# The last batch routed and sent in halves of its tiles, and another timetable for the sends

## The chip, the cores and the metric

The kernel runs on one core of a Trainium2 chip. Its metric is device time in microseconds (us) of one execution; lower is better. Five engines work side by side and meet at semaphores: PE (TensorE, matrix products and transposes), DVE (VectorE), ACT (ScalarE), POOL (GpSimd) and SP (SyncE, which only issues transfers). Each runs its own instructions strictly in the order in which they are written, so an instruction that waits also holds up everything behind it on its engine.

## The reference

Eight batches of 512 tokens with 256 features go through one transformer block whose two normalisations are modulated per batch by a small vector:

```
mod = silu(c) @ wmod                     # six rows per batch: sa, ca, ga, sb, cb, gb
h = layernorm(x) * (1 + ca) + sa
x = x + ga * attention(h)                # 16 heads of 16, band of 64 tokens to either side
h = layernorm(x) * (1 + cb) + sb
scores = sigmoid(h @ gate_w.T)           # 64 experts in 8 groups of 8
chosen = the 8 best experts of the 4 best groups, for each token
pos = how many earlier tokens chose the same expert; a token counts if pos < 256
y = w_down[e] . (silu(w_gate[e] . h) * (w_up[e] . h))
x = x + gb * sum over chosen of weight * y
```

So each token makes eight (expert, position) pairs. The kernel writes its row into eight places of a table of 64 x 256 slots; a row whose position is 256 or more is dropped by a bounds check.

## The kernel before, in words

A batch has four tiles of 128 tokens (T = 4). The program has two stages. The first works through the batches; the second, the expert stage, reads the table and can begin only when every row of every batch has been written, because SP waits for all sends ahead of its first load of slots (the loop over `sent` behind `store_x1(last)`).

**The first stage** is written slot by slot: a batch `now` has 20 slots (`SLOTS`), five for each of four groups of heads, and each engine's `body` emits in each slot the attention work of `now` and, by the table `AT`, steps of its neighbours. In the slots of batch b run: the attention of b; the layernorm and projections of b + 1; for b - 1 the steps whose names begin with c or e: `c_xb` (POOL, bias and residual, L611 and L613), `c_onT` and `c_op` (output projection, PE), `c_x1` and `c_stats` (DVE, L1281 to L1294), `c_rstd` (POOL, four small instructions, L625 to L631), `c_xhat` (ACT, L805), `c_norm` (DVE, L1303), `c_h2T`, `c_lg`, `c_ex` (transposes, router product, exponential), `c_route` (38 dependent steps on DVE in 12 parts, recorded at L1313), `e_cnt` and `e_key` (positions; `dest` at L1404), and `c_xs` (POOL, L619, the residual times its gate, stored by SP).

**The sends.** For b - 2 POOL runs `send` (L642): an indirect DMA for one of 4 x 8 = 32 (tile, choice) pairs, 128 rows each. The table `SEND` says how many are issued in each slot; `send_some` waits for the exponentials of the slot before it issues any. Batches 2 to 7 thus send batches 0 to 5. POOL also does the differences of `a_split` (L596, L599, L604), which cut projected values into bf16 parts, and `a_rstd` (L580 to L586).

**After the last slot** POOL still has batch 6's 32 sends, `c_xb`, `c_rstd` and `c_xs` of batch 7, and batch 7's 32 sends, in this order:

```
c_xb(last)
for i in range(10): send(pre, i)
c_rstd(last); c_xs(last)
for i in range(10, T * K): send(pre, i)
for i in range(T * K): send(last, i)
```

Meanwhile PE, ACT and DVE run batch 7's own chain over all four tiles at once: projection, statistics, (POOL's `c_rstd`), `c_xhat`, `c_norm`, transposes, router product, `c_route`, `e_key`.

In slot 2 of every group DVE's `split_m` writes two small rows `M` (L1258, L1260); PE turns them, ACT copies them to `MT`, and a small DMA puts them into `Qs`, for which the next group's first scores wait.

## Time and profile before

| | us |
|---|---|
| three runs: median (lowest to highest) | 1011.29 (1009.36 to 1011.98) |
| the profiled execution: its own time | 1009.15 |
| its span, first to last instruction | 1007.4 |
| busy: PE 72%, POOL 64%, DVE 54%, ACT 37% | |

The profiled execution lies 2.1 us under the median. Its page cuts the span into 40 slices of 25 us. From the 25th to the 28th slice (about 605 to 705 us) the engines other than POOL are nearly idle and the DMA engines move 2 to 4 tenths of their share or less; that is the stretch between the two stages. A line such as `622.40 0.30 DVE L1294 ... x2` is: start, duration of the merged instructions, engine, line, operation, and in brackets how long the engine stood idle before it and what ended that.

### The profile page before, as it was taken

The page shows a single profiled execution, that of the slowest core. Times are in us where ns is not written, and L with a number is a line of the kernel's source. Part 1 is how long each engine was busy: PE and PEld are TensorE (multiplying, and loading weights), DVE is VectorE, ACT ScalarE, POOL GpSimd, SP SyncE. Part 2 cuts the span into 40 slices and gives each one's busy share as a digit, 9 for nine tenths or more (in the row PEclk, how much of TensorE's full clock was granted, in tenths as well). Part 3 has the DMA queues.
Part 4 walks back from the last instruction along what each step waited for, and adds up shares of the span by engine and source line. Part 5 has one row for each costly group of instructions (what it writes and reads, how often), then busy time and mean ns, then how long its engine had stood idle before and what let it go on. Part 6 is the DMA issues. An engine that isn't in the chain of part 4 may idle for free.

```text
span 1007.4 us, 15482 instructions
## 1 busy us (share of the span) xinstructions
PE 728.0 (72%) x4732; PEld 477.4 (47%) x4732; DVE 543.9 (54%) x1974; ACT 374.6 (37%) x827; POOL 643.7 (64%) x592
## 2 busy tenths in 40 slices
PE   4689998897897878978978765200699988888200
PEld 2345564553554554554554443200588777667100
DVE  3566679768878777778688564520122222222028
ACT  2145654444454544544534331100254333333100
POOL 5106331785886884886885556777388888888630
PEclk9879998987997997998988778555799999999655
DMA  8694987356456545535535349400699998988878
GB/s 300 168 336 168 354 278 221 124 180 222 144 166 228 187 141 169 180 105 157 169 104 191 100 143 269 128 8 4 200 271 272 260 246 162 163 152 177 223 203 333
DMA packets 165133, 191.58 MB, mean 190 GB/s; under 512 B 21497, under 2 KB 146581, under 8 KB 165052
## 3 DMA queue, kind: packets, MB, share of 16 engines
q1 hardware_dynamic: 128636, 134.27, 41.6%
q0 software_dynamic: 30720, 38.03, 18.3%
q10 hardware_dynamic: 5696, 18.30, 5.1%
q8 instruction: 38, 0.62, 0.3%
q14 instruction: 43, 0.35, 0.1%
HBM read 100.77 MB, written 110.67 MB: 210 GB/s over the span
## 4 chain that ended last, share of the span: by engine, by line
PE 35%; issue 18%; DVE 15%; POOL 12%; DMA 11%; ACT 4%; another core or an unknown queue 3%; SPq 2%; POOLq 0%; ACTq 0%; DVEq 0%
DMA acc_d<-ys,xg 8%; POOL acc_d L725 6%; PE stageA L952 5%; PE scores L980 4%; PE outT L1022 4%; PE scoresT L1002 4%; PE scoresT L1181 3%; PE scoresT L1006 3%; DVE junk L1249 3%; POOL slots_d L642 2%; PE stageC L1077 2%; PE stageA L962 2%; PE stageC L1059 1%; PE turns L1032 1%
## 5 line engine op out<-in xcount | busy, mean ns | idle before, releaser
L642 POOL DMA_INDIRECT slots_d<-H,dest x256 | 259.2, 1012 | 116.8 <-issue 64.9
L1249 DVE CUSTOM_DVE_ANT_0 junk<-scores,mask 128x256 bf16<-128x256 f32 x512 | 188.1, 420 | 98.4 <-PE scores L980 90.8
L725 POOL DMA_INDIRECT acc_d<-ys,xg x128 | 198.5, 1550 | 60.9 <-issue 30.2
L779 ACT ACTIVATE PT<-scoresT 128x512 f32<-128x512 f32 (+1 forms) x320 | 153.4, 508 | 155.5 <-PE scoresT L1006 112.8
L1181 PE MATMUL scoresT<-xgT,wgu 128*128 128x256 f32 x512 | 127.5, 393 | 23.7 <-ACT xgT L873 22.0
L1002 PE MATMUL scoresT<-mask,identb 128*128 128x512 bf16 (+1 forms) x320 | 117.0, 366 | 22.0 <-DMA Qs<-MT 12.9
L980 PE MATMUL scores<-Ks,Qs 96*128 96x256 bf16 x512 | 107.5, 295 | 28.1 <-DVE mrowmax L1249 21.9
L1181 PEld LDWEIGHTS scoresT<-xgT,wgu 128*128 128x128 f32 x512 | 96.2, 194 | 48.4 <-ACT xgT L873 32.0
L1006 PE MATMUL scoresT<-Qs,Ks 98*128 98x256 bf16 (+1 forms) x640 | 117.2, 267 | 0.0
L1022 PE MATMUL outT<-PT,Va 128*32 128x256 f32 (+1 forms) x1280 | 95.4, 371 | 2.2 <-ACT PT L779 2.2
L596 POOL TENSOR_TENSOR r<-p,parts 128x512 f32<-128x512 f32 x32 | 39.3, 1228 | 77.3 <-ACT parts L771 75.8
L1006 PEld LDWEIGHTS scoresT<-Qs,Ks 98*128 98x128 bf16 x640 | 67.0, 105 | 42.7 <-issue 13.5
L1532 DVE COPY xgT<-stageA 128x256 f32<-128x256 f32 x32 | 13.6, 425 | 119.6 <-issue 53.0
L952 PE MATMUL stageA<-hT,wqkv 128*128 128x512 f32 x128 | 73.0, 699 | 4.3 <-ACT p L767 2.4
L980 PEld LDWEIGHTS scores<-Ks,Qs 96*128 96x128 bf16 x512 | 45.6, 104 | 40.6 <-DVE mrowmax L1249 27.3
L1169 PE MATMUL scores<-ident,xg 128*128 128x128 f32 x128 | 25.0, 278 | 52.1 <-DMA xg<-slots_d 52.1
L1002 PEld LDWEIGHTS scoresT<-mask,identb 128*128 128x128 bf16 x320 | 33.1, 104 | 49.2 <-issue 19.8
L1532 DVE COPY xgT<-stageC 128x256 f32<-128x256 f32 x32 | 13.6, 425 | 76.2 <-PE stageC L1169 50.9
L873 ACT ACTIVATE xgT<-scores 128x256 f32<-128x256 f32 x64 | 24.7, 386 | 67.5 <-issue 67.5
L962 PE MATMUL stageA<-wqkv,hT 128*128 128x256 f32 x160 | 42.3, 405 | 10.0 <-DVE Va L1232 7.1
L886 ACT ACTIVATE ys<-turns,xg 128x256 f32<-128x256 f32 x64 | 26.9, 471 | 58.9 <-DMA acc_d<-ys,xg 49.4
L886 ACT ACTIVATE ys<-outT,xg 128x256 f32<-128x256 f32 x64 | 26.9, 471 | 56.5 <-DMA acc_d<-ys,xg 49.4
(195 smaller groups left out, 1193.7 us busy)
## 6 DMA issues: line engine op xcount, KB each, us to landing
xg<-slots_d SPq DMA_DIRECT2D x64, 324.0 KB
slots_d<-blank ACTq DMA_DIRECT2D x26, 648.0 KB, 5.3
parts_d<-parts SPq DMA_DIRECT2D x32, 384.0 KB
Qs<-parts_d SPq DMA_DIRECT2D x96, 128.0 KB
Ks<-parts_d SPq DMA_DIRECT2D x90, 128.0 KB
acc_d<-zero SPq DMA_DIRECT2D x32, 272.0 KB
wgu<-L_ffn_w_gate_dram SPq DMA_DIRECT2D x64, 128.0 KB, 2.8
wgu<-L_ffn_w_up_dram SPq DMA_DIRECT2D x64, 128.0 KB, 2.9
```

What stands on the lines that cost most here:

```text
L642: pool.indirect_dma_start(out=slots_d[:, :], in_=H2[bt.par][:, t, :], in_offset=None, out_offset=bass.IndirectOffsetOnAxis(ap=dest[bt.par] ...
L725: pool.indirect_dma_start(out=acc_d[ACC[e]][:, :], in_=ys[e % NY][:, h, :], in_offset=None, out_offset=bass.IndirectOffsetOnAxis(ap=xg[e % ...
L779: sc_.activation(PT[m % NPT][:, :, 0:w], src, ACT.Exp).then_inc(sems["exp"], 1)
L886: sc_.activation(ys[e % NY][:, h, :], yb[:, h * D:(h + 1) * D], ACT.Copy, scale=xg[e % NX][:, h, D + e:D + e + 1]).then_inc(mo["yc"], 1)
L952: last = mm(bA[:, :], wqkv[:, k, f * P:(f + 1) * P], hT[:, k, BAND:BAND + S], start=(k == 0), stop=(k == C - 1))
L962: last = mm(bA[:, i * D:(i + 1) * D], hT[:, k, u * P:(u + 1) * P], wqkv[:, k, 2 * D:3 * D], start=(k == 0), stop=(k == C - 1))
L980: last = mm(bS[n % 2][:, i * 2 * P:(i + 1) * 2 * P], q[0:MROW, h, t * P:(t + 1) * P], kk[0:MROW, h, t * P:(t + 2) * P], start=True, stop=True)
L1002: mm(bST[m % 2][:, 0:2 * (hi - lo)].rearrange("p (h q) -> p h q", h=2), identb[:], half.unsqueeze(1).to_broadcast([P, 2, hi - lo]), start= ...
L1006: last = mm(bST[m % 2][:, i * (hi - lo):(i + 1) * (hi - lo)], kk[0:KROWS, h, u * P:(u + 1) * P], q[0:KROWS, h, lo:hi], start=False, stop=T ...
L1022: last = mm(bO[32 * j:32 * j + 32, lo:hi], Va[bt.par][rows, u, HQ * g + j, :], PT[m % NPT][rows, i, 0:hi - lo], start=(u == 0), stop=(u == ...
L1181: last = mm(bST[par][:, a * CAP:(a + 1) * CAP], wgu[e % NW][:, a, k, :], xgT[par][:, k, :], start=(k == 0), stop=(k == C - 1))
L1249: ins = v.tensor_tensor_reduce(out=junk[:, i, :], in0=bS[n % 2][:, i * 2 * P:(i + 1) * 2 * P], in1=mask[:, edge, :], scale=1.0, scalar=TAK ...
```

## The change

It does four things. (1) `SEND` has other numbers: slots 0 to 4 of a batch issue 1, 1, 1, 1, 1 sends instead of 1, 2, 1, 2, 2, later slots more. (2) In the slots of the last batch a second table, `LAST`, places batch 6's steps one to four slots earlier than `AT` (its key in slot 15 instead of 19), with two PSUM banks in turn; `SEND_LAST` ends batch 5's sends in slot 18, and `SEND_SELF` issues three of batch 6's in slots 18 and 19. (3) The constants of batch 7 are loaded in slot 10 and its `c_xb` runs in slot 13. (4) After the last slot batch 7's statistics, normalisation, transposes, router product, routing, counts and keys run over two tiles at a time; POOL computes the two halves of `c_rstd` among the sends; `c_xs` is gone from POOL, DVE writes the product to `xc` instead; and each half's 16 sends wait for that half's key alone.

```
+LAST = dict(
+    xb=(1,), onT=(2, 2), op=(3, 3), x1=(3, 4), x1_store=(9,), xs=(8,), stats2=(4, 4), c_rstd=(4,), xhat=(5,), norm2=(6, 6),
+    h2T=(7, 7), lg=(8,), route=(8, 9, 9, 10, 10, 11, 11, 12, 13, 13, 14, 14), cnt=(14,), key=(15,), zero=(3,),
+    load_c=(10,), xb_self=(13,),
+)
-SEND = {20: 1, 21: 2, 22: 1, 23: 2, 24: 2, 25: 2, 26: 2, 27: 1, 28: 2, 29: 2, 30: 2, 31: 1, 32: 2, 33: 1, 34: 2,
-        35: 1, 36: 1, 37: 2, 38: 1, 39: 2}
+SEND = {20: 1, 21: 1, 22: 1, 23: 1, 24: 1, 25: 2, 26: 3, 27: 2, 28: 2, 29: 1, 30: 2, 31: 2, 32: 2, 33: 1, 34: 1,
+        35: 2, 36: 2, 37: 1, 38: 2, 39: 2}
+SEND_LAST = {SLOTS + slot: 1 if slot < 5 or slot == 18 else 2 for slot in range(19)}
+SEND_SELF = {18: 1, 19: 2}
+def sends(now, slot):
+    table = SEND if now.b < B - 1 else SEND_LAST
+    return sum(n for s, n in table.items() if s < SLOTS + slot), table.get(SLOTS + slot, 0)
+HALVES = (slice(0, T // 2), slice(T // 2, T))
+HALF_PARTS = [0, 3, 7, 11, 14, 17, 20, 23, 27, 27, 28, 32, 34]
+        PAIR = (bC, bA)
...
             def send(bt, i):
-                if i == 0:
+                if bt.b == B - 1 and i % (T * K // 2) == 0:
+                    half = i // (T * K // 2)
+                    after(pool, "key", bt, 2 * half + 2)
+                    after(pool, "idc", bt, half + 1)
+                    after(pool, "route", bt, HALF_PARTS[-1] * (half + 1))
+                    after(pool, "h2", bt, 2 * half + 2)
+                elif i == 0:
...
+                    if not nxt:
+                        for _ in at("xb_self", slot, now):
+                            c_xb(now)
+                        for i in range(SEND_SELF.get(slot, 0)):
+                            send(prev, sum(n for s, n in SEND_SELF.items() if s < slot) + i)
...
-            c_xb(last)
-            for i in range(10):
+            ready = sum(SEND_SELF.values())
+            for i in range(ready, ready + 6):
                 send(pre, i)
-            c_rstd(last)
-            c_xs(last)
-            for i in range(10, T * K):
+            c_rstd(last, HALVES[0])
+            send(pre, ready + 6)
+            c_rstd(last, HALVES[1], 4)
+            for i in range(ready + 7, T * K):
                 send(pre, i)
             for i in range(T * K):
                 send(last, i)
...
+            half_xhat(0)
+            half_xhat(1)
+            half_h2T(0)
+            half_ex(0)
+            half_h2T(1)
+            half_ex(1)
...
+            half_h2T(0)
             after(pe, "key", last, -1)
-            c_lg(last)
-            e_cnt(last, LATE["cnt"])
+            half_lg(0)
+            half_h2T(1)
+            half_lg(1)
+            half_cnt(0)
+            half_cnt(1)
...
-            c_norm(last, 0)
-            c_norm(last, 1)
-            for k in range(12):
-                c_route(last, k)
-            e_key(last, LATE["cnt"])
+            for half, ts in enumerate(HALVES):
+                c_norm(last, 0, ts, 2 * half)
+                c_norm(last, 1, ts, 2 * half)
+            v.tensor_tensor(xc[:], x1[:], mr[:, 3, :].unsqueeze(1).to_broadcast([P, T, D]), ALU.mult
+                            ).then_inc(sems["xs"], 1)
+            for half, ts in enumerate(HALVES):
+                for k in range(12):
+                    c_route(last, k, ts, HALF_PARTS, half)
+                e_key(last, LATE["cnt"][half], ts, half)
```

The functions `half_xhat`, `half_h2T`, `half_ex` (ACT) and `half_h2T`, `half_lg`, `half_cnt` (PE) are the old steps over `HALVES[half]`; `c_rstd`, `c_norm`, `c_route` and `e_key` take a slice of tiles in the same way, so each of their instructions is issued twice, with half the elements.

**POOL after the last slot.** `H_0` holds the rows of batch 6 and `H_1` those of batches 5 and 7. Before, with batch 5's last sends at the top:

```order
L642 DMA slots_d<-H_1,dest 16384x324 x12
L611 TENSOR_TENSOR gbo<-mr,bo 128x256
L613 TENSOR_TENSOR xc<-xc,gbo 128x1024
L642 DMA slots_d<-H_0,dest 16384x324 x10
L625 TENSOR_SCALAR ve<-mv 128x4
L627 TENSOR_TENSOR rs<-ve,half_c 128x4
L629 TENSOR_SCALAR nmean<-mv 128x4
L631 TENSOR_TENSOR nmean<-nmean,rs 128x4
L619 TENSOR_TENSOR x<-x,mr 128x1024
L642 DMA slots_d<-H_0,dest 16384x324 x22
L642 DMA slots_d<-H_1,dest 16384x324 x32
```

With the change, from `c_xb` in slot 13 on:

```order
L633 TENSOR_TENSOR gbo<-mr,bo 128x256
L635 TENSOR_TENSOR xc<-xc,gbo 128x1024
L670 DMA slots_d<-H_1,dest 16384x324 x9
L670 DMA slots_d<-H_0,dest 16384x324 x9
L647 TENSOR_SCALAR ve<-mv 128x2
L649 TENSOR_TENSOR rs<-ve,half_c 128x2
L651 TENSOR_SCALAR nmean<-mv 128x2
L653 TENSOR_TENSOR nmean<-nmean,rs 128x2
L670 DMA slots_d<-H_0,dest 16384x324
```

Behind these follow the second half's four small instructions, 22 sends of batch 6 and 32 of batch 7. `c_xb` has moved ahead of the last 9 sends of batch 5, `c_xs` is gone, and 9 sends instead of 10 stand between batch 5's last and the first `c_rstd`.

**POOL in slots 1 to 5 of a middle batch** (here batch 5, which sends batch 3 out of `H_1`). Before:

```order
L596 TENSOR_TENSOR r<-p_1,parts 128x512
L599 TENSOR_TENSOR parts<-p_1,parts 128x512
L642 DMA slots_d<-H_1,dest 16384x324
L611 TENSOR_TENSOR gbo<-mr,bo 128x256
L613 TENSOR_TENSOR xc<-xc,gbo 128x1024
L642 DMA slots_d<-H_1,dest 16384x324
L604 TENSOR_TENSOR parts<-r,parts 128x512
L642 DMA slots_d<-H_1,dest 16384x324 x4
L625 TENSOR_SCALAR ve<-mv 128x4
```

With the change:

```order
L618 TENSOR_TENSOR r<-p_1,parts 128x512
L621 TENSOR_TENSOR parts<-p_1,parts 128x512
L633 TENSOR_TENSOR gbo<-mr,bo 128x256
L635 TENSOR_TENSOR xc<-xc,gbo 128x1024
L670 DMA slots_d<-H_1,dest 16384x324
L626 TENSOR_TENSOR parts<-r,parts 128x512
L670 DMA slots_d<-H_1,dest 16384x324 x2
L647 TENSOR_SCALAR ve<-mv 128x4
```

One send fewer stands ahead of `c_xb`, which now follows the second difference directly, and three fewer ahead of `c_rstd`.

## Rows read from the trace of the kernel before

**Rows 1.** Windows, after the last slot: length, then busy us (instructions) by engine.
```profile
611.20:709.50 98.30, 15.35 (x63) 11.83 (x59) 25.51 (x74) 5.45 (x10) 73.27 (x72) 0.55 0.31 90
```
**Rows 2.** Chain of waits in order of time (start, us, what), end of first stage.
```profile
645.87 67.49 issue
```
**Rows 3.** Timeline of POOL, from batch 7's last slot to the last send.
```profile
611.17 0.97 POOL L642 DMA_INDIRECT slots_d<-H,dest  x1 [1.76 <-ACT PT L779]
...
630.30 0.23 POOL L625 TENSOR_SCALAR ve<-mv 128x4 f32<-128x4 f32 x1
...
632.07 0.20 POOL L631 TENSOR_TENSOR nmean<-nmean,rs 128x4 f32<-128x4 f32 x1
634.54 3.38 POOL L619 TENSOR_TENSOR x<-x,mr 128x1024 f32<-128x1024 f32 x1 [2.27 <-ACT H L805]
...
640.26 0.97 POOL L642 DMA_INDIRECT slots_d<-H,dest  x1 [0.30 <-issue]
...
667.65 0.98 POOL L642 DMA_INDIRECT slots_d<-H,dest  x1 [0.30 <-issue]
...
707.36 0.98 POOL L642 DMA_INDIRECT slots_d<-H,dest  x1 [0.30 <-issue]
```
**Rows 4.** Timeline of SP's queue: the first load of the expert stage.
```profile
709.50 7.46 SPq L512 DMA_DIRECT2D xg<-slots_d  x12
```
**Rows 5.** Timeline of DVE after the last slot, batch 7's own chain.
```profile
622.40 0.30 DVE L1294 BATCH_NORM_AGGREGATE mv<-stats 128x2 f32<-128x6 f32 x2
...
645.90 0.58 DVE L1313 TENSOR_SCALAR ex<-ex 128x256 f32<-128x256 f32 x1 [6.90 <-ACT ex L816]
...
665.18 0.18 DVE L1404 TENSOR_SCALAR dest<-near 128x32 uint32<-128x32 f32 x1 [2.76 <-remote]
```
**Rows 6.** Timeline of DVE, slots 2 to 5 of batch 5 (statistics of batch 4).
```profile
407.42 0.98 DVE L1258 TENSOR_SCALAR M<-mrowmax 128x16 bf16<-128x16 f32 x1
408.44 0.18 DVE L1260 SCALAR_TENSOR_TENSOR M<-mrowmax,M 128x16 bf16<-128x16 f32 x1
...
413.63 2.02 DVE L1284 TENSOR_TENSOR x<-x,xc 128x512 f32<-128x512 f32 x1
...
419.78 0.30 DVE L1294 BATCH_NORM_AGGREGATE mv<-stats 128x2 f32<-128x6 f32 x2
```
**Rows 7.** Timeline of POOL, the same slots of batch 5.
```profile
407.19 1.17 POOL L599 TENSOR_TENSOR parts<-p,parts 128x512 bf16<-128x512 f32 x1
...
409.54 0.75 POOL L611 TENSOR_TENSOR gbo<-mr,bo 128x256 f32<-128x256 f32 x1
410.37 2.36 POOL L613 TENSOR_TENSOR xc<-xc,gbo 128x1024 f32<-128x1024 f32 x1
...
413.91 1.18 POOL L604 TENSOR_TENSOR parts<-r,parts 128x512 bf16<-128x512 f32 x1
...
420.54 0.23 POOL L625 TENSOR_SCALAR ve<-mv 128x4 f32<-128x4 f32 x1
```
**Rows 8.** Timeline of ACT, slot 6 of batch 5.
```profile
422.63 2.07 ACT L805 ACTIVATE H<-x,nmean,rs 128x256 f32<-128x256 f32 x4 [4.34 <-POOL nmean L631]
```
**Rows 9.** Timelines of POOL and DVE, slot 2 of batch 1 (no sends yet).
```profile
120.35 2.36 POOL L613 TENSOR_TENSOR xc<-xc,gbo 128x1024 f32<-128x1024 f32 x1
...
122.19 0.55 DVE L1258 TENSOR_SCALAR M<-mrowmax 128x16 bf16<-128x16 f32 x1
122.77 1.08 DVE L1260 SCALAR_TENSOR_TENSOR M<-mrowmax,M 128x16 bf16<-128x16 f32 x1
```
**Rows 10.** Timelines of DVE and POOL, slot 12 of batch 4.
```profile
372.15 2.99 DVE L1258 TENSOR_SCALAR M<-mrowmax 128x16 bf16<-128x16 f32 x1
...
372.75 2.35 POOL L619 TENSOR_TENSOR x<-x,mr 128x1024 f32<-128x1024 f32 x1
```
**Rows 11.** Timeline of ACT in batch 7: waits on nothing the profile can name.
```profile
558.46 0.66 ACT L779 ACTIVATE PT<-scoresT 128x256 f32<-128x256 f32 x2 [4.79 <-remote]
...
582.64 0.60 ACT L811 ACTIVATE onT<-stageC 128x512 f32<-128x512 f32 x1 [6.24 <-remote]
```

More of the change, by code:

```diff
@@ L464, in body @@
                         zero_acc(now)
-                    for _ in at("x1_store", slot) if prev else []:
+                    for _ in at("x1_store", slot, now) if prev else []:
                         store_x1(prev)
@@ L468, in body @@
                         early_w(now, slot)
+                    for _ in at("load_c", slot, now) if not nxt else []:
+                        load_c(now)
             def early_w(now, slot):
@@ L647, in send_some @@
             def send_some(bt, now, slot, part):
-                n = SEND.get(SLOTS + slot, 0)
+                first, n = sends(now, slot)
                 mine = range(0, n, 2) if part == 0 else range(1, n, 2)
@@ L653, in send_some @@
                 for i in mine:
-                    send(bt, SENT_BEFORE[SLOTS + slot] + (i // 2 if part == 0 else (n + 1) // 2 + i // 2))
+                    send(bt, first + (i // 2 if part == 0 else (n + 1) // 2 + i // 2))
             def body(prev, now, nxt):
@@ L660, in body @@
                         a_rstd(bt)
-                    for _ in at("xb", slot) if prev else []:
+                    for _ in at("xb", slot, now) if prev else []:
                         c_xb(prev)
-                    for _ in at("c_rstd", slot) if prev else []:
+                    for _ in at("c_rstd", slot, now) if prev else []:
                         c_rstd(prev)
@@ L668, in body @@
                         a_split(bt, n)
-                    for _ in at("xs", slot) if prev else []:
+                    for _ in at("xs", slot, now) if prev else []:
                         c_xs(prev)
@@ L1043, in c_onT @@
                 after(pe, "on", bt, QUADS)
-                if bank is bC and k == 0:
+                if bank is bA and bt.b == B - 2:
+                    after(pe, "v", batch(B), 0)
+                elif bank is bC and k == 0:
                     after(pe, "key", bt, -1)
@@ L1163, in turn_x @@
                 if e == 1:
-                    after(pe, "key", batch(B - 1), 2)
+                    after(pe, "key", batch(B - 1), 4)
                 need(pe, mo["xTc"], e - 1)
@@ L1375, in c_route @@
-                    v.tensor_copy(Spre[:, 0, :], Spre[:, T, :]).then_inc(sems["pre"], 1)
+                    step(v.tensor_scalar, selb[:, es], rep[:, gr, :].rearrange("p g e -> p (g e)"), TAKEN / 1.5, None, ALU.is_lt)
+                    if ts.start == 0:
+                        v.tensor_copy(Spre[:, 0, :], Spre[:, S // P, :]).then_inc(sems["pre"], 1)
                     after(dve, "route", bt, done[0])
-                    for t in range(T):
+                    for t in range(ts.start, ts.stop):
@@ L1402, in e_key @@
                     v.max(near[:, t, :], key[:, t, :]).then_inc(sems["near"], 1)
-                after(dve, "near", bt, T)
-                v.tensor_scalar(dest[bt.par][:], near[:], -1.0, BEHIND, ALU.mult, ALU.add).then_inc(sems["key"], 1)
+                after(dve, "near", bt, ts.stop)
+                v.tensor_scalar(dest[bt.par][:, ts, :], near[:, ts, :], -1.0, BEHIND, ALU.mult, ALU.add
+                                ).then_inc(sems["key"], 1)
             gg = gates[:, 0].rearrange("b k d -> b (k d)")
@@ L1439, in body @@
                         split_m(*ahead)
-                    for part in at("route", slot) if prev else []:
+                    for part in at("route", slot, now) if prev else []:
                         c_route(prev, part)
-                    for _ in at("key", slot) if prev else []:
+                    for _ in at("key", slot, now) if prev else []:
                         e_key(prev)
```

218 lines of the change are left out of this document (127 added, 91 removed).

## The prediction

> **What bounds the kernel now.** I read the page first: its slices show a stretch between the two stages in which only POOL works. The windows put a number on it [rows 1]: of the 98.3 us after the last slot POOL is busy 73.3, DVE 25.5, PE 15.4. The chain of waits says the same in another way: one piece of 67.5 us called "issue" ends the first stage [rows 2], an engine that waits for nothing visible while it issues one transfer after another. POOL's timeline says which [rows 3]: its sends follow each other from 640.26 to 707.36, the last 32 of them (667.65 to 707.36) every 39.71 / 31 = 1.28 us, and the first load of slots is issued at 709.50 [rows 4]. So the end of the first stage is the end of POOL's list. What stands ahead on that list counts in full; what DVE, PE and ACT do counts only where POOL waits for it.
>
> In the middle batches it is different. There POOL, DVE and ACT meet at the second layernorm. ACT stands idle 4.34 us for POOL's `nmean` [rows 8]; POOL begins `c_rstd` at 420.54 straight behind sends [rows 7], though its input was ready at 419.78 + 0.30 = 420.08 [rows 6].
>
> **The change, part by part.**
>
> *After the last slot.* Before, POOL works through 64 sends there, and waits besides: it reaches `c_rstd` at 630.30, ends it at 632.27, waits for ACT, and leaves `c_xs` at 637.92 [rows 3]; these 7.6 us carry no send. With the change, three of the 64 move into slots 18 and 19, `c_xb` into slot 13, `c_xs` to DVE, and `c_rstd` begins once two tiles have their statistics. In the trace these two are ready at 622.40 + 0.30 = 622.70 [rows 5].
>
> Is POOL there by then? Ahead of `c_rstd` stand batch 5's last send, gated by slot 17's exponentials, and nine of batch 6, the gate of the old last send being that of slot 19. Even if the run of ten began only where that old send does, at 611.17 [rows 3], it would end at 611.2 + 10 x 1.28 = 624.0, 1.3 us late. Begun two slots earlier it waits for DVE. I take 622.8 as the start.
>
> Then: the first `c_rstd` 2.0 (632.27 - 630.30), one send 1.3, the second `c_rstd` 2.0, and the last of 54 sends starts 53 x 1.28 = 67.8 later: 622.8 + 2.0 + 1.3 + 2.0 + 0.2 for gaps + 67.8 = 696.1. Before it started at 707.36: **11.3 us earlier**. The list runs beside DVE's routing for longer now; between 640.26 and 667.65, with the old routing beside it, 21 steps took 27.39 us, or 1.304 each. Twice that excess is 2 x 21 x 0.024 = 1.0 at most. I take 11, with 9.7 to 11.3 from these bounds.
>
> Is batch 7's first key ready? Its sends are due 22 x 1.28 behind the second `c_rstd`, at about 656. The routing of four tiles took 645.90 to 665.36 [rows 5], 19.5 us; half the elements cannot cost more. Before, 13.6 us passed from the end of `c_rstd` to its begin (632.27 to 645.90), with the normalisation of four tiles and a slow `c_xs` beside it. From 624.8 that gives 638.4 and, with nothing halved, a key at 657.9; with both halved 624.8 + 6.8 + 9.7 = 641. The halves share DVE with a product of all tiles, so I take about 646, ten us early. The second key has another 20.5 us (16 sends). Everything DVE, PE and ACT gain or lose by halves lies under the sends: zero, at worst 2 us from the first bound.
>
> *The constants of batch 7.* Their load and `c_xb` (0.7 + 2.4 us of POOL) move under slots in which POOL has two sends for each. Zero.
>
> *The middle batches (2 to 6).* Three sends fewer ahead of `c_rstd` bring POOL there 3.8 us sooner, so it waits for the statistics: 0.4 us at once. Besides, DVE's `x` at L1284 took 2.02 us, and ended half a microsecond behind POOL's L604 (413.91 to 415.09) [rows 6, 7]. With one send fewer ahead, that difference ends 1.3 us sooner and `x` should end about 0.9 sooner. Both together make 1.3.
>
> Against that, `c_xb` now follows L599 directly. DVE's `M` at L1258 began at 407.42 and ended with L599 at 408.4; its second row at L1260 then ran in 0.18, while POOL issued a send [rows 6, 7]. With that send gone, POOL's bias product (0.75) starts just there. Batch 1, which has no sends, shows what follows: `M` ended with `c_xb` (122.71), and the second row was held 1.08 us by the next difference [rows 9]. I take 0.6 us for the second row, about 0.4 on the way to the next group's scores: net **0.9 per batch, 4 us in five batches**. The bounds are 5 x 1.3 = 6.5 gained, and the loss told under the rivals.
>
> The Trainium skill (SBUF — State Buffer, section Who interferes with whom) states that VectorE instructions with two SBUF inputs, or in a two-port mode, and GpSimd instructions reading SBUF exclude each other, and the later one blocks until the first has finished. By that rule alone the second row waits 0.7 us for the bias product, and the sum would be 3.5 us in place of 4.
>
> *Batch 7's slots.* The same steps in other slots; POOL's list is shorter than the time. ACT waits there 4.79 and 6.24 us for nothing the profile can name [rows 11]. Such waits can move with the order or vanish. I take zero and 5 us to either side.
>
> *The expert stage* keeps its 1007.4 - 709.5 = 297.9 us.
>
> Sum: 1009.15 - 11 - 4 = 994 for the profiled execution. It lay 2.1 us under the median of the runs, so about **995** as a time of several runs.
>
> **The rivals.**
>
> 1. *Only the end gains.* The middle batches' wait is moved on: what POOL does not send in slots 0 to 4 it sends later, and another step waits. For it: POOL has hardly any slack there. Against it: `c_rstd` is the step ACT stands still for. 1011 - 11 = about 1000.
>
> 2. *The middle batches gain more.* In batch 4 `M` in slot 12 was held 2.99 us through a send and `c_xs` (372.75 to 375.10) [rows 10]. With `c_xs` about 1.3 us later against DVE, `M` slips ahead of it and something less urgent is held. Two us in each of batches 2, 4 and 6 on top: about 988.
>
> 3. *Slower: DVE's second row loses its port to all of `c_xb`.* Place: slot 2 of batches 2 to 6, L1260, in front of the transpose, copy and small DMA for which the next group's scores wait. Price: if it is passed over between bias product and sum, as `M` was between send and `c_xs` [rows 10], it ends near 411.7 instead of 408.6, 3.1 us, in five batches 15.5. Less 11 from the end that is 4.5 slower, about 1015. It decides above 2.8 us per batch; at 2.2 the change is worth nothing. Against it: in batch 1 `M` did get in behind `c_xb` with a difference queued [rows 9].
>
> 4. *Key late.* DVE's two routings in a row hold POOL before batch 7's sends. By the upper bound 2 us, so about 997; it would need a first key after 656.
>
> 5. *No effect at the end.* If POOL came to the last slot behind its timetable, the extra sends would only shift. Against it: it idles 1.76 us there [rows 3].
>
> **How the numbers follow.** About 0.3% (3 us) is what a measurement can tell from no change. Chances: the forecast 0.53, rival 1 0.16, rival 2 0.14, rival 3 0.12 (half of it slower, most of the rest nothing), rivals 4 and 5 0.05. So faster 0.87, same 0.07, slower 0.06. The range runs from rival 2 with 4 us of batch 7's waits gone, 984, to rival 1 with 5 us more of them, 1005.
>
> **What would show it.** Right, step by step: POOL's `c_rstd` of two tiles starts with DVE's second aggregate and about 54 sends follow without a gap above 0.4 us; the last send starts 11 us sooner against the end of the last slot; `dest` of the first half is written some ten us before POOL needs it; in middle batches ACT's wait at `c_xhat` falls from 4.3 to about 3.5 us and L1284 to under 1.3. Wrong: an idle gap on POOL ahead of batch 7's sends (rival 4); L1260 at 3 us in slot 2 (rival 3); batches of the same length as before with `c_rstd` in time (rival 1).

## The result, and the profile after

The change makes the kernel slower. Ten runs of it beside ten of the kernel before have medians of 1025.30 us (1018.32 to 1027.84) and 1011.87 us (1007.28 to 1017.40). The ratio is 1.0119, with a 95% interval of 1.0086 to 1.0151. The prediction was 995 us.

The profiled execution of the change took 1027.77 us (span 1026.0), 18.6 us more than the one of before. It is longer than nine of the ten runs, so the parts below add up to 18.6 and not to the 13.4 between the medians. PE's first product of a slot marks where a slot begins.

| stretch, us | before | after | difference |
|---|---|---|---|
| start to batch 2 | 180.1 | 179.6 | -0.5 |
| batch 2 | 74.5 | 74.9 | +0.4 |
| batch 3 | 71.5 | 76.8 | +5.3 |
| batch 4 | 74.5 | 77.3 | +2.8 |
| batch 5 | 72.3 | 78.9 | +6.6 |
| batch 6 | 69.0 | 70.6 | +1.6 |
| batch 7, to the begin of its slot 19 | 65.8 | 71.5 | +5.7 |
| slot 19 to the first load of slots | 101.9 | 99.7 | -2.2 |
| expert stage | 297.9 | 296.7 | -1.2 |

So batches 2 to 6 lose 16.7 us where a gain of 4 was forecast, and the end gains 2.2 where 11 were forecast.

**The steps that were meant to get shorter did.** DVE's and ACT's timelines of the change in batch 5 answer to [rows 6, 8]:

```profile
416.53 0.65 DVE L1352 SCALAR_TENSOR_TENSOR M<-mrowmax,M 128x16 bf16<-128x16 f32 x1
...
422.11 0.72 DVE L1376 TENSOR_TENSOR x<-x,xc 128x512 f32<-128x512 f32 x1
...
430.28 2.07 ACT L839 ACTIVATE H<-x,nmean,rs 128x256 f32<-128x256 f32 x4 [3.60 <-POOL nmean L653]
```

ACT's wait for `nmean` is 3.60 instead of 4.34, `x` takes 0.72 instead of 2.02, and the second row of `M` takes 0.65 instead of 0.18. The first and the last are the forecast sizes, and `x` gained a little more than forecast (under 1.3).

**What grew is a wait of DVE.** The view of waits for DVE in batches 2 to 6 of the change (line, what it waited for: us in all, times, longest):

```profile
DVE junk L1341 <- remote: 38.4, 8, 7.3
DVE junk L1341 <- PE scores L1040: 34.3, 38, 3.1
```

The same of the kernel before, where the line is L1249:

```profile
DVE junk L1249 <- PE scores L980: 55.8, 48, 4.8
...
DVE junk L1249 <- remote: 1.1, 1, 1.1
```

This is DVE's first maximum of a slot, which reads PE's score product. Both labels together make 72.7 us in place of 56.9. "Remote" means that the semaphore was updated just before the step starts, but that no instruction which makes this update had ended in the 1.5 us ahead of it. Batch 5 of the change, slots 6 to 9, on POOL, PE, DVE and ACT:

```profile
430.32 1.09 POOL L670 DMA_INDIRECT slots_d<-H,dest  x1 [0.16 <-issue]
...
439.86 0.97 POOL L670 DMA_INDIRECT slots_d<-H,dest  x1 [0.30 <-issue]
440.85 1.17 POOL L618 TENSOR_TENSOR r<-p,parts 128x512 f32<-128x512 f32 x1
...
436.98 0.38 PE L1040 MATMUL scores<-Ks,Qs 96*128 96x256 bf16 x2
...
440.74 0.42 DVE L1341 CUSTOM_DVE_ANT_0 junk<-scores,mask 128x256 bf16<-128x256 f32 x1 [5.87 <-remote]
...
440.70 0.39 ACT L813 ACTIVATE PT<-scoresT 128x256 f32<-128x256 f32 x1 [0.82 <-remote]
```

POOL issues eight sends from 430.32 to 440.83 with 0.3 us between them. PE starts the first score product of slot 9 at 436.98. DVE, which needs it, starts at 440.74, 3.76 us later, and ACT, which reads another product of that slot, at 440.70: both just as the run of sends ends. The same place in the kernel before:

```profile
429.67 0.98 POOL L642 DMA_INDIRECT slots_d<-H,dest  x1 [0.30 <-issue]
430.66 1.18 POOL L596 TENSOR_TENSOR r<-p,parts 128x512 f32<-128x512 f32 x1
...
429.97 0.38 PE L980 MATMUL scores<-Ks,Qs 96*128 96x256 bf16 x2
...
431.86 0.42 DVE L1249 CUSTOM_DVE_ANT_0 junk<-scores,mask 128x256 bf16<-128x256 f32 x1 [4.64 <-PE scores L980]
```

Here six sends run in a row, and the reader comes 1.89 us behind the start of the product. So the kernel before pays already, only less. I call this distance the **lag**: from the start of the first score product of slot 9 to DVE's first maximum on it. It is the quantity to watch below. Batch 1 of the kernel before, which sends nothing, shows it undisturbed, at about 0.42 us:

```profile
143.16 0.38 PE L980 MATMUL scores<-Ks,Qs 96*128 96x256 bf16 x2
...
143.57 0.43 DVE L1249 CUSTOM_DVE_ANT_0 junk<-scores,mask 128x256 bf16<-128x256 f32 x1 [2.53 <-PE scores L980]
```

**The end.** The window from slot 19's first product to the first load of slots answers to [rows 1] (which begins later in its slot), POOL's timeline to [rows 3] and SP's to [rows 4]:

```profile
629.59:729.28 99.69, 18.18 (x84) 12.86 (x80) 29.00 (x106) 6.46 (x14) 66.99 (x72) 0.55 0.29 84
```

```profile
625.39 0.97 POOL L670 DMA_INDIRECT slots_d<-H,dest  x1 [2.11 <-ACT PT L813]
...
639.46 0.98 POOL L670 DMA_INDIRECT slots_d<-H,dest  x1 [0.30 <-issue]
652.48 0.23 POOL L647 TENSOR_SCALAR ve<-mv 128x2 f32<-128x2 f32 x1 [12.04 <-DVE mv L1386]
...
658.19 1.08 POOL L670 DMA_INDIRECT slots_d<-H,dest  x1 [0.16 <-issue]
...
727.13 0.97 POOL L670 DMA_INDIRECT slots_d<-H,dest  x1 [0.30 <-issue]
...
729.28 1.39 SPq L534 DMA_DIRECT2D xg<-slots_d  x3
```

POOL issues twelve sends in a row from 625.39 to 640.44 and then stands idle for 12.04 us: the statistics of the first two tiles come late. From 658.19 on 54 sends follow without a gap, as forecast; batch 7's first key is in time. Why the statistics are late is seen one step earlier, on PE, ACT and SP:

```profile
632.91 1.35 PE L1082 MATMUL outT<-PT,Va 64*32 64x128 f32 x8 [2.14 <-issue]
641.75 1.11 PE L1099 MATMUL turns<-ident,OTs 128*128 128x128 f32 x4 [7.48 <-issue]
...
641.10 0.60 ACT L826 ACTIVATE OTs<-outT 128x512 f32<-128x512 f32 x1 [7.53 <-remote]
...
641.09 0.37 SPq L430 DMA_DIRECT2D wgu<-L_ffn_w_gate_dram  x1
```

PE's last `outT` product ends at 634.26. Two engines wait for it on the same semaphore: ACT to copy it, SP to load the next weights. Both go on at 641.1, 6.8 us later and within 0.01 us of each other, 0.7 us behind POOL's last send. PE itself waits for ACT's copy. Two waiters that start together were not each late for a reason of their own; what they wait for came late: the trace has that semaphore's update at 641.08. In the kernel before, with one send (at 611.17) beside this product, ACT follows at once:

```profile
610.95 0.68 PE L1022 MATMUL outT<-PT,Va 64*32 64x128 f32 x8 [2.16 <-ACT PT L779]
...
611.68 0.60 ACT L792 ACTIVATE OTs<-outT 128x512 f32<-128x512 f32 x1 [0.51 <-PE outT L1022]
```

### The profile page after: what moved, and what is told of

It reads as the page before. It is cut to its first block, busy times and chain, and to the rows that moved or that the text cites. A ratio compares the mean times of both kernels' runs of the same rounds, so it can differ in the third digit from the quotient of the medians.

```text
span 1026.0 us, 15533 instructions
## 1 busy us (share of the span) xinstructions
PE 743.2 (72%) x4735; PEld 483.4 (47%) x4735; DVE 546.3 (53%) x2010; ACT 376.4 (37%) x828; POOL 638.3 (62%) x595
## 4 chain that ended last, share of the span: by engine, by line
PE 37%; issue 18%; DVE 17%; DMA 12%; POOL 8%; another core or an unknown queue 5%; ACT 3%; ACTq 1%; POOLq 0%; SPq 0%; DVEq 0%
DMA acc_d<-ys,xg 9%; POOL acc_d L759 6%; PE stageA L1012 5%; PE outT L1082 4%; PE scoresT L1066 4%; PE scoresT L1062 4%; PE scores L1040 4%; DVE junk L1341 4%; PE stageC L1121 3%; PE scoresT L1273 2%; DVE M L1350 2%; PE stageA L1022 2%; PE turns L1092 2%; DMA Qs<-MT 2%
## 5 line engine op out<-in xcount | busy, mean ns | idle before, releaser
L1062 PE MATMUL scoresT<-mask,identb 128*128 128x512 bf16 (+1 forms) x320 | 120.8, 378 | 32.2 <-DMA Qs<-MT 12.6
L1040 PE MATMUL scores<-Ks,Qs 96*128 96x256 bf16 x512 | 111.2, 304 | 23.6 <-DVE mrowmax L1341 18.7
L1066 PE MATMUL scoresT<-Qs,Ks 98*128 98x256 bf16 (+1 forms) x640 | 121.4, 274 | 0.0
L1012 PE MATMUL stageA<-hT,wqkv 128*128 128x512 f32 x128 | 67.1, 649 | 3.4 <-ACT p L801 2.4
L1022 PE MATMUL stageA<-wqkv,hT 128*128 128x256 f32 x160 | 45.2, 426 | 10.1 <-DVE Va L1324 9.0
```

The costliest lines, as they stand in the source:

```text
L1012: last = mm(bA[:, :], wqkv[:, k, f * P:(f + 1) * P], hT[:, k, BAND:BAND + S], start=(k == 0), stop=(k == C - 1))
L1022: last = mm(bA[:, i * D:(i + 1) * D], hT[:, k, u * P:(u + 1) * P], wqkv[:, k, 2 * D:3 * D], start=(k == 0), stop=(k == C - 1))
L1040: last = mm(bS[n % 2][:, i * 2 * P:(i + 1) * 2 * P], q[0:MROW, h, t * P:(t + 1) * P], kk[0:MROW, h, t * P:(t + 2) * P], start=True, stop=True)
L1062: mm(bST[m % 2][:, 0:2 * (hi - lo)].rearrange("p (h q) -> p h q", h=2), identb[:], half.unsqueeze(1).to_broadcast([P, 2, hi - lo]), start= ...
L1066: last = mm(bST[m % 2][:, i * (hi - lo):(i + 1) * (hi - lo)], kk[0:KROWS, h, u * P:(u + 1) * P], q[0:KROWS, h, lo:hi], start=False, stop=T ...
```

## The experiments

Fourteen kernels, each against the kernel before on the same chip. The letters in the expectations: A, the new table `SEND` of batches 2 to 6 is what costs; B, the last batch's part costs; C, a product is held by an unbroken run of sends; D, POOL's time in those slots is what holds the others; E, sends moved into slots 0 to 4 cost nothing there; F, they delay the statistics step; G, it is the sending itself.

**1. The change with the old `SEND`** (`e1_old_send`; in the change):

```
-SEND = {20: 1, 21: 1, 22: 1, 23: 1, 24: 1, 25: 2, 26: 3, 27: 2, 28: 2, 29: 1, 30: 2, 31: 2, 32: 2, 33: 1, 34: 1,
-        35: 2, 36: 2, 37: 1, 38: 2, 39: 2}
+SEND = {20: 1, 21: 2, 22: 1, 23: 2, 24: 2, 25: 2, 26: 2, 27: 1, 28: 2, 29: 2, 30: 2, 31: 1, 32: 2, 33: 1, 34: 2,
+        35: 1, 36: 1, 37: 2, 38: 1, 39: 2}
```

> The changed kernel with the old numbers of sends in batches 2 to 6; last batch and halves as changed. Theory A (the new numbers of sends cost the middle batches their time: there batch 7 begins 16.2 us later than before): batch 7 begins near 542 again and the time falls by 12 to 16 us from 1025, to 1009 to 1013. Theory B (the middle batches vary by themselves and the loss lies in the last batch): batch 7 begins anywhere from 540 to 558 and the time stays at 1020 to 1027.

Ratio 0.9957 (0.9925 to 0.9989), median 1002.92. In the profiled execution batches 2 to 6 take 358.7 us instead of 378.5, and slot 19 to the first load 93.5, 8.4 shorter than before. That execution is the fastest of its ten (995.74), so both flatter the kernel; between the medians the gain over the kernel before is 5.3 us. A holds.

**2. The new `SEND` alone** (`e2_new_send_alone`; in the kernel before, the diff of experiment 1 turned round).

> The kernel before with nothing but the new numbers of sends in batches 2 to 7. Theory A: batch 7 begins near 556 and the time is 1022 to 1028. Theory B: within 4 us of the kernel before. What the prediction had for this part alone: 4 us faster, 1007.

Ratio 1.0115 (1.0068 to 1.0163): as large as the whole loss of the change, from one table. Batches 2 to 6 take 374.6 us instead of 361.7.

**3. The halves alone** (`e3_halves_alone`; in experiment 1):

```
-LAST = dict(
-    xb=(1,), onT=(2, 2), op=(3, 3), x1=(3, 4), x1_store=(9,), xs=(8,), stats2=(4, 4), c_rstd=(4,), xhat=(5,), norm2=(6, 6),
...
+LAST = dict(AT, load_c=(10,), xb_self=(13,))
-SEND_LAST = {SLOTS + slot: 1 if slot < 5 or slot == 18 else 2 for slot in range(19)}
-SEND_SELF = {18: 1, 19: 2}
+SEND_LAST = SEND
+SEND_SELF = {}
```

> The kernel before with only the halves after the last slot (and the last constants and their bias product in slots 10 and 13 of batch 7); no other timetable in batch 7, no sends of batch 6 in its slots, old numbers of sends everywhere. If the halves and what leaves POOL's list there are worth what the prediction says less three sends (11 minus 3.8): 7 us faster than before, 1004. If what delays the first statistics (7.5 us between the last products and their copy in the changed kernel) belongs to the halves: same as before or slower, 1011 to 1016.

Ratio 0.9954 (0.9921 to 0.9988). The earlier timetable of batch 6 and the three early sends add nothing that can be told from this.

**4. Early sends moved far back** (`e4_early_sends_to_late_slots`; in the kernel before, slots 1, 3 and 4 give one send each to slots 15, 16 and 18):

```
-SEND = {20: 1, 21: 2, 22: 1, 23: 2, 24: 2, 25: 2, 26: 2, 27: 1, 28: 2, 29: 2, 30: 2, 31: 1, 32: 2, 33: 1, 34: 2,
-        35: 1, 36: 1, 37: 2, 38: 1, 39: 2}
+SEND = {20: 1, 21: 1, 22: 1, 23: 1, 24: 1, 25: 2, 26: 2, 27: 1, 28: 2, 29: 2, 30: 2, 31: 1, 32: 2, 33: 1, 34: 2,
+        35: 2, 36: 2, 37: 2, 38: 2, 39: 2}
```

> The kernel before, with the sends taken out of slots 1, 3 and 4 and put into slots 15, 16 and 18; slots 5 to 14 keep theirs. If the cost of the new numbers lies in slots 6 and 7, where POOL now issues eight sends in a row ahead of a difference that ACT has ready: at most 1011, perhaps 1007. If it lies in the fewer early sends (the bias product right behind the difference, against DVE's rows of maxima): 1016 to 1025.

Ratio 1.0066 (1.0024 to 1.0108), median 1014.00, between the two expectations. Slots 5 to 8 keep their run of six and slots 9 to 11 their length (3.8, 3.2, 4.0), but slot 16 takes 5.3 to 9.3 us (before 4.4 to 7.7), behind runs of seven and eight. The loss goes where the run goes.

**5. A short pause after every fourth send** (`e5_pause_after_four`; in the change, a fill of 128x512 that takes 0.55 us):

```
+                    if run[0] == 4 and now.b < B - 1:
...
+                        gp.memset(pz[:], 0.0).then_inc(s_pause, 1)
...
+                        run[0] = 0
                     send(bt, first + (i // 2 if part == 0 else (n + 1) // 2 + i // 2))
+                    run[0] += 1
```

> The changed kernel, with one fill of a 128x512 scratch tile (some 0.5 to 1 us of POOL) between two sends wherever five would follow each other without another POOL step, in batches 2 to 6. Theory C (what costs is an unbroken run of sends: from the fifth or sixth on, DVE and ACT see PE's results 2 to 7 us late, and the delay ends with the run): the runs of eight become four and four, the wait of DVE at the maxima of slot 9 falls from 5.9 to under 3, and the time from 1025 to 1012 to 1018 in spite of the added POOL work. Theory D (the order against POOL's own steps costs: with eight sends in a row the differences come late): the fill only adds, 1025 to 1032.

Ratio 1.0111 (1.0046 to 1.0176): no help in time. The lag is 0.68 to 3.98 us. The time, 1025.85, is the one that D gave (D falls in experiment 10). C, that the run has to be unbroken, falls as it was stated.

**6. Two sends into the run** (`e6_two_sends_into_run`; in the kernel before, slot 3 gives one send to slot 6 and slot 4 one to slot 7):

```
-SEND = {20: 1, 21: 2, 22: 1, 23: 2, 24: 2, 25: 2, 26: 2, 27: 1, 28: 2, 29: 2, 30: 2, 31: 1, 32: 2, 33: 1, 34: 2,
...
+SEND = {20: 1, 21: 2, 22: 1, 23: 1, 24: 1, 25: 2, 26: 3, 27: 2, 28: 2, 29: 2, 30: 2, 31: 1, 32: 2, 33: 1, 34: 2,
...
```

> The kernel before, with one send moved from slot 3 to 6 and one from 4 to 7: eight in a row behind the statistics' step in place of six; slots 9 to 19 as before. Theory C or D: slots 9 to 11 longer by 1 to 3 us per batch, slot 7 shorter by 0.3 to 1.4; 5 to 8 us slower, 1013 to 1016. If the late slots are what costs (slot 16): no slower than before.

Ratio 1.0048 (1.0024 to 1.0072). Runs of eight again, DVE waits of 7.24, 7.35 and 7.56 us for "remote", batches 2 to 6 374.1 us. Two moved sends bring the waits of the change into the kernel before. Slots 9 to 11 of the five batches are 5.6 us longer in all than in the kernel before, and slots 12 to 16, whose sends are the old ones, 7.8. Experiments 10, 11 and 14 start from this kernel.

**7. Runs of four in slots 5 to 8** (`e7_runs_of_four`; in experiment 1):

```
-SEND = {20: 1, 21: 2, 22: 1, 23: 2, 24: 2, 25: 2, 26: 2, 27: 1, 28: 2, 29: 2, 30: 2, 31: 1, 32: 2, 33: 1, 34: 2,
...
+SEND = {20: 1, 21: 2, 22: 1, 23: 2, 24: 2, 25: 1, 26: 1, 27: 1, 28: 2, 29: 3, 30: 2, 31: 2, 32: 2, 33: 1, 34: 2,
...
```

> The changed kernel with a table for batches 2 to 6 made from the old one that leaves four sends in a row behind the statistics' step (slots 5, 6 and 8 one fewer) and puts three into slots 9, 10 and 11, among the differences. Theory C: slot 7 and the next ones lose what is left of their waits, 1 to 3 us per batch under the kernel with the old table; 990 to 1000. If six in a row cost nothing: the same as with the old table, 1003, or slower by the later differences.

Ratio 1.0020 (0.9986 to 1.0053), a miss. The lag is 0.42 or 0.43 in all five batches, since no product falls into these runs; but runs of seven and eight now stand in slots 12 to 16, and ACT waits 4.2 to 8.5 us around slot 16 in batches 3 to 6.

**8. Experiment 1 with the pauses** (`e8_old_send_with_pause`; the diff of experiment 5 in experiment 1).

> The changed kernel with the old table and the same fills: runs of six and seven become four and two or three. Theory C: ACT's waits of 2 to 3.5 us around slot 16 (382.35 and 237.22 in the look at the old table) go, at 0.7 us of POOL for each fill: 998 to 1004. If the fill only adds: 1004 to 1010.

Ratio 0.9947 (0.9920 to 0.9975), not to be told from experiment 1. The lag is 0.42 to 2.84 us.

**9. More sends early** (`e9_early_sends`; in experiment 1):

```
-SEND = {20: 1, 21: 2, 22: 1, 23: 2, 24: 2, 25: 2, 26: 2, 27: 1, 28: 2, 29: 2, 30: 2, 31: 1, 32: 2, 33: 1, 34: 2,
...
+SEND = {20: 2, 21: 2, 22: 2, 23: 2, 24: 2, 25: 1, 26: 1, 27: 1, 28: 2, 29: 2, 30: 2, 31: 1, 32: 2, 33: 1, 34: 2,
...
```

> The changed kernel with a table for batches 2 to 6 that sends two in each of slots 0 to 4 (ten in place of eight) and one fewer in slots 5 and 6: the opposite of the change's table. Theory E (each send moved out of slots 0 to 4 into 5 to 18 costs, since there PE's results reach DVE and ACT late beside sends, and in the early slots they don't): 2 to 6 us under the kernel with the old table, ratio 0.990 to 0.994. Theory F (the early sends cost at the second layernorm's statistics step, as the prediction had it; the gain of the other way is only eaten elsewhere): the same as the old table, 0.996, or slower.

Ratio 1.0057 (1.0024 to 1.0090). ACT's wait for `nmean` grows to 5.63 and slot 7 to 8.4 to 9.1 us. E falls, F holds: sends in slots 0 to 4 do cost, at the step that the prediction named. The old table stands between two costs.

**10. Fills in place of sends** (`e10_fills_for_sends`; in experiment 6; a fill of 128x1150 takes 1.06 us, and the nine sends of slots 5 to 8 are left out):

```
                 for i in mine:
+                    if 5 <= slot <= 8 and now.b < B - 1:
...
+                        gp.memset(pz[:], 0.0).then_inc(s_pause, 1)
...
+                        continue
                     send(bt, SENT_BEFORE[SLOTS + slot] + (i // 2 if part == 0 else (n + 1) // 2 + i // 2))
```

> The kernel with eight sends in a row behind the statistics' step (two moved from slots 3 and 4), with the nine sends of slots 5 to 8 of batches 2 to 6 replaced by fills of a scratch tile that hold POOL about as long (128x1150, some 1.25 us each); so nine of 32 sends of batches 0 to 4 are left out. Theory D (POOL's own later steps come late): slots 9 to 11 stay long, DVE's wait in slot 9 of 5.8 to 7.6 us stays. Theory G (it is the sends themselves, not POOL's time): that wait goes, slots 9 to 11 are 3.8, 3.2 and 4.0 again, and the batches are 2 to 5 us shorter than with the sends.

Ratio 0.9950 (0.9916 to 0.9984), against 1.0048 for experiment 6: batches 2 to 6 lose 15.6 us of their length, 7.9 of them in slots 9 to 11 and 7.2 in slots 12 to 16. POOL, PE and DVE in slot 9 of batch 5:

```profile
419.37 9.23 POOL L661 MEMSET pz<- 128x1150 f32 x8
...
426.25 0.38 PE L990 MATMUL scores<-Ks,Qs 96*128 96x256 bf16 x2
...
426.67 0.42 DVE L1259 CUSTOM_DVE_ANT_0 junk<-scores,mask 128x256 bf16<-128x256 f32 x1 [2.44 <-PE scores L990]
```

POOL is as busy as with sends, and DVE follows the product by 0.42 us. It is the sends and not POOL's time: D falls, G holds.

**11. Sends that write nothing** (`e11_rows_dropped`; in experiment 6, the rows of batches 0 to 4 are placed beyond the table):

```
-v.tensor_scalar(dest[bt.par][:], near[:], -1.0, BEHIND, ALU.mult, ALU.add)
+v.tensor_scalar(dest[bt.par][:], near[:], -1.0, BEHIND + (2.0 ** 21 if bt.b < 5 else 0.0), ALU.mult, ALU.add)
```

> The same kernel with eight sends in a row, with the places of all rows of batches 0 to 4 set beyond the table, so that their sends write nothing; the number of sends and their pace stay. If the rows' traffic is what delays PE's results: the waits in slots 9 to 11 and 16 go, and batches 2 to 4 shorten by 2 to 5 us. If issuing is enough: the waits stay at 5.8 to 7.6 us and the time within 0.3% of the kernel whose rows are written.

Ratio 1.0074 (1.0036 to 1.0111). The waits stay (7.24, 7.25, 7.31 us), although the queue of the sends moves 0.09 MB in 7148 packets between 200 and 540 us, against 18.57 MB in 7097 packets in experiment 6. Issuing is enough; the rows need not be written.

**12. The statistics first** (`e12_statistics_first`; experiment 1 with none of batch 6's sends ahead of the first `c_rstd` and one between the two):

```
-SEND_SELF = {18: 1, 19: 2}
+SEND_SELF = {}
...
-            for i in range(ready, ready + 6):
-                send(pre, i)
             c_rstd(last, HALVES[0])
-            send(pre, ready + 6)
+            send(pre, 0)
             c_rstd(last, HALVES[1], 4)
-            for i in range(ready + 7, T * K):
+            for i in range(1, T * K):
                 send(pre, i)
```

> The changed kernel with the old table in batches 2 to 6, and with no send of batch 6 ahead of the last batch's two statistics steps (all 32 follow them). Theory G: with POOL quiet beside them, the products of the last projection are seen at once and the second aggregate of the first half ends 15.0 us behind slot 19's first product, as in the kernel before, and not 16.7 to 22.8; the time is 10 to 14 us longer, since twelve sends move behind. If the lateness is the chain's own (halves, other order): 16.7 to 22.8 as with the sends.

PE's last `outT` product, ACT's copy of it and POOL, in this kernel:

```profile
609.63 1.67 PE L1079 MATMUL outT<-PT,Va 128*32 128x256 f32 x16
...
611.38 0.60 ACT L823 ACTIVATE OTs<-outT 128x512 f32<-128x512 f32 x1 [1.27 <-PE outT L1079]
...
607.33 0.98 POOL L670 DMA_INDIRECT slots_d<-H,dest  x1 [0.30 <-issue]
622.95 0.23 POOL L647 TENSOR_SCALAR ve<-mv 128x2 f32<-128x2 f32 x1 [14.65 <-DVE mv L1383]
```

And the same of experiment 1, with SP's load on the same semaphore:

```profile
603.05 1.00 PE L1082 MATMUL outT<-PT,Va 128*32 128x256 f32 x16
...
606.79 0.60 ACT L826 ACTIVATE OTs<-outT 128x512 f32<-128x512 f32 x1 [3.19 <-remote]
...
606.78 0.37 SPq L430 DMA_DIRECT2D wgu<-L_ffn_w_gate_dram  x1
...
613.89 0.97 POOL L670 DMA_INDIRECT slots_d<-H,dest  x1 [0.30 <-issue]
619.32 0.22 POOL L647 TENSOR_SCALAR ve<-mv 128x2 f32<-128x2 f32 x1 [4.45 <-DVE mv L1386]
```

Without sends behind 608.31 the copy starts 0.08 us after the product's end (611.30), and the statistics stand 14.2 us behind slot 19's first product. With them the copy starts 2.74 us after it (604.05), and the statistics 16.7 behind. The other traces sort the same way: in the ten with four or more sends in a row beside that product the copy starts 2.7 to 7.7 us after it, and in the six without it starts 0.05 to 0.09 us after it. The two shortest runs, four sends in experiment 2 and five in experiment 4, already cost 2.8 us. As a change this is no use: POOL is idle for 14.65 us and the sends come later by as much; ratio 0.9985 (0.9954 to 1.0015), 5.4 us more than experiment 1 by the medians where 10 to 14 were expected (14.4 between the profiled executions, 1010.14 and 995.74, the fastest of experiment 1).

**13. The residual's product on DVE in all batches** (`e13_product_on_dve`; experiment 1 with `c_xs` taken from POOL):

```
-                gp.tensor_tensor(x1[:], x1[:], mr[:, 3, :].unsqueeze(1).to_broadcast([P, T, D]), ALU.mult
...
+                        v.tensor_tensor(x1[:], x1[:], mr[:, 3, :].unsqueeze(1).to_broadcast([P, T, D]), ALU.mult
...
```

> The changed kernel with the old table of sends, and with the product of the residual and its gate on DVE in every batch (1.2 us there) in place of POOL (2.4 us). Theory H (in half of the batches DVE's maxima of slot 12 wait 3 us for that product on POOL, and slots 12 to 16 are then 1 to 4 us longer): no wait of 2.9 us at the maxima any more, and 1 to 3 us per batch less: ratio 0.985 to 0.992. Rival: DVE's added 1.2 us and the sends that now come 2.4 us sooner against slots 12 to 16 eat it: 0.994 to 1.000.

Ratio 0.9937 (0.9902 to 0.9972), not the 0.985 to 0.992 of H. No `M` waits over 1.5 us any more ([rows 10] had 2.99), but with `c_xs` gone seven or eight sends stand in a row ahead of slot 16, and ACT waits 4.0 to 4.6 us there. Its interval overlaps those of experiments 1, 3 and 8.

**14. Sends spaced out** (`e14_spaced_sends`; in experiment 6, a fill of 1.08 us behind each send of slots 5 to 8):

```
                     send(bt, SENT_BEFORE[SLOTS + slot] + (i // 2 if part == 0 else (n + 1) // 2 + i // 2))
+                    if 5 <= slot <= 8 and now.b < B - 1:
...
+                        gp.memset(pz[:], 0.0).then_inc(s_pause, 1)
...
```

> The kernel with eight sends in a row behind the statistics' step, and a fill of 1.1 us behind each send of slots 5 to 8: the same sends at half the pace, POOL's following differences some 9 us later. Rate counts: DVE's wait in slot 9 goes (under 1 us), and what is left is the later differences; number counts: the wait stays at 5 us or more or grows, and ends with the last of the sends. The time is no test by itself: 1015 to 1035 either way.

POOL, PE and DVE in slot 9 of batch 5:

```profile
455.93 1.08 POOL L661 MEMSET pz<- 128x1150 f32 x1
457.17 0.97 POOL L643 DMA_INDIRECT slots_d<-H,dest  x1 [0.17 <-issue]
458.14 1.07 POOL L661 MEMSET pz<- 128x1150 f32 x1
...
457.77 0.38 PE L988 MATMUL scores<-Ks,Qs 96*128 96x256 bf16 x2
...
458.19 0.42 DVE L1257 CUSTOM_DVE_ANT_0 junk<-scores,mask 128x256 bf16<-128x256 f32 x1 [3.11 <-PE scores L988]
```

PE's product starts while a send is being issued, and the lag is 0.42 us all the same. In this place the rate of the sends counts, not that there are sends. The kernel is far slower than expected, 1.0447 (1.0379 to 1.0515), median 1058.05: the list is longer than the time, and the rest is sent in runs of up to ten in slots 16 to 18, with ACT waits up to 8.32 us.

The lag of slot 9, worked out in the same way in each trace from the two rows shown above for batch 5:

| slots 5 to 8 | kernel | lag in batches 2 to 6, us |
|---|---|---|
| fills only | experiment 10 | 0.42 in all five |
| sends spaced by fills | experiment 14 | 0.42 in all five |
| six sends in a row | before | 0.56 (the run had ended 0.8 us ahead of it), 1.90, 2.11, 1.89, 1.68 |
| six in a row | experiment 1 | 1.83, 1.86, 2.05, 1.70, 1.82 |
| six in a row | experiments 3, 4, 12 and 13 | 0.42 to 2.64 |
| eight in a row | the change | 5.22, 3.81, 4.23, 3.76, 3.79 |
| eight in a row | experiment 2 | 3.77, 1.26, 4.21, 1.22, 2.07 |
| eight in a row | experiment 6 | 4.48, 4.14, 2.80, 4.57, 2.83 |
| eight, nothing written | experiment 11 | 1.31, 5.12, 4.22, 2.72, 2.77 |

The ranges of six and eight overlap. Their middle values are 1.86 us (30 lags) and 3.79 us (15 lags, without experiment 11).

## Why the prediction was wrong

**The middle batches: the step that failed is the price of a moved send.** The prediction priced what the three sends cost in slots 0 to 4 and let them land in slots 5 to 8 at nothing; "both together make 1.3" and "net 0.9 per batch" hold only then. The gains came: 3.60, 0.72, 0.65 as above, and slot 7 falls from 7.6 to 9.1 us to 6.3 to 7.4. Over the five batches slots 5 to 8 are 7.7 us shorter and slots 0 to 4 are 2.2 longer, 5.5 net where 4 were forecast. But behind `c_rstd` eight sends follow each other in place of six. The lag grows by 4.66, 1.91, 2.12, 1.87 and 2.11 us, 12.7 in all, and slots 9 to 11 are 20.0 us longer. Slots 12 to 16 add 3.1, since slot 16 is longer in batches 3 to 5 and shorter in 2 and 6, and slots 17 to 19 give back 0.9. That makes the 16.7. How much of it is the lower clock, below, is not separated.

Rival 1 named the place ("what POOL does not send in slots 0 to 4 it sends later, and another step waits") and priced it at the gain it takes back and no more. A loss was there to be seen: the two rows of before shown above have the reader of a score product 1.89 us behind it, beside sends, and batch 1 of before has 0.42. I read the 4.64 us at the end of the second row as waiting for PE, because the profile names PE, and did not set it against PE's own row.

**The end: one start that was taken over.** The sum let POOL begin `c_rstd` at 622.8, because the statistics were ready at 622.70 [rows 5], 15.1 us behind slot 19's first product. In the change they come 22.8 behind it: 7.7 us. In the trace of before POOL issues one send at 611.17 [rows 3], waits 2 us and does `c_xb`, and ACT's copy starts 0.05 us behind PE's last `outT` product (611.63 to 611.68); with the change `c_xb` is gone from there and a run of twelve sends stands in its place. The lateness differs from one profile to the next: in the seven with the change's end (the change and experiments 1, 5, 7, 8, 9 and 13) the statistics come 16.7 to 22.8 us behind slot 19's first product, and 2.2 to 8.4 us are gained there. The rest, 1.35 us, are terms a little too small: from the first `c_rstd` to the last send 74.65 us, not 73.3 (a pitch of 68.94 / 53 = 1.301 us, the second `c_rstd` 2.5 in place of 2.0). So 11.3 - 7.7 - 1.35 = 2.2 was left. In experiment 1 the statistics are only 1.6 us late, and 8.4 was left. Three sums of the prediction do not come out as written, though none decides: a late start of 1.2 and a slower pace of 1.0 give a lower bound of 9.1 and not 9.7, five times 0.9 is 4.5, and 994 with 2.1 added is 996.

**Batch 7's slots: a term that was put at zero.** They lost 5.7 us against a margin of 5 either way. The seven profiles with the change's tables for this batch take 67.4 to 71.5 us, but for experiment 1 (64.9); seven with the old ones (before and experiments 2, 4, 6, 10, 11 and 14) take 62.3 to 65.8. Experiment 3, which keeps the old tables but has the constants and `c_xb` in these slots, takes 68.1. Each of these is one profiled execution. So what the change moves into these slots costs some microseconds. Which part of it does is open: the waits of [rows 11] carry the label of those told here, but were not tested by themselves.

**What held.** The expert stage (-1.2 us); the first key in time and 54 sends without a gap (rival 4 did not occur); POOL idle ahead of `c_rstd`, against rival 5. Rival 3, the only one on the slower side, did not occur: the second row of `M` takes 0.64 to 0.65 us in all five batches, not 3.1. The Trainium skill (SBUF — State Buffer, section Who interferes with whom) states that VectorE and GpSimd lock each other out of their shared ports for a whole instruction. The row of 0.65 us agrees with that: it ends at 417.18, and POOL's bias product at 417.14. Rival 2 did not occur either: in slot 12 `M` is held 2.96 to 3.00 us in batches 3 to 5, through a send and `c_xs`, as it was in batches 2 and 4 before. The sign was slower by another mechanism than the one that was priced.

**What stays open** is what holds PE's updates back. The trace also records when a semaphore was updated. Between 100 and 175 us of the kernel before, ahead of its first send, all 167 updates of PE stand 0.01 to 0.03 us behind the end that the profile gives for their product. Beside the six sends of batch 5 it is different: six products of slot 9 end between 430.13 and 431.36, and their six updates stand between 431.80 and 432.05, in the same order, 0.04 to 0.06 us apart and behind the last send, which ended at 430.65. In the change the score product that ended at 437.36 has its update at 440.72, 0.02 us ahead of DVE's start. So the updates come late, one behind the other as out of a queue, and the readers follow them at once.

The Trainium skill (Perfetto Trace Analysis, section Tensor Engine Instruction) says that the profile's end of a product is an estimate, and that the semaphore goes out only when PSUM has acknowledged the write. Without sends the trace agrees with that end to 0.03 us. Whether beside a run the acknowledgement is late, or the update is long on its way, no run here tells.

Nor is a run of sends alone enough: in batch 6 of experiment 12 the lag is 0.42 though six sends run beside the product, and among the 54 sends at the end products of PE that end at 661.78 and 662.63 have their updates within 0.01 us. Nor does the delay always last as long as the run: in experiment 1 the copy starts 8 us before its run of sends ends. When an update is held and when not is therefore not settled. It is also not excluded that the recording of the trace takes part: beside the sends some records are missing, and of the 256 updates of the score products in the change 232 are on record.

## What to carry to other kernels

Where POOL issues indirect transfers back to back, measure the distance from a PE product's start to its reader before moving any: if it is longer beside a run than elsewhere, a send put into that run can cost the critical path, as it did here (1.0115 in experiment 2, 1.0048 in experiment 6), though POOL has time for it. "Remote" waits, and a wait that names PE while PE's own row is long over, are the sign. Here the versions that gain keep the old table and take the halves of the last batch: 0.994 to 0.996 of the time before (experiments 1, 3, 8 and 13).
